# A transformer block with quantised feed-forward: short paths of both weight groups in one run of the programs, and the second group's conversions on ScalarE

## The edit

GpSimd no longer converts the second group (m from 4 on). ScalarE does, one tile behind g_hi of each of pieces 4 to 10, with a semaphore of its own. Two looks move from after the last head's results to before them. The two branches of TensorE and VectorE become nested: the short path stands first, and the second group's branch stands inside each path of the first, with VectorE's last results inside too.

```diff
@@ -778,7 +779,10 @@
             def gate_up(i, general):
                 m, t0, t1 = PIECES[i]
                 g, half = group_of(m), t0 // HALF
-                pe.wait_ge(whi_done, m + 1)
+                if g == 0:
+                    pe.wait_ge(whi_done, m + 1)
+                else:
+                    pe.wait_ge(whi_late_done, m - EARLY + 1)
                 if i in (0, EARLY):
 
                     for w in range(2):
...
@@ -849,13 +853,20 @@
                         if what == "down" and i < FIRST_OF_SECOND:
                             down_lo(i)
 
-            for g in range(2):
+            def from_group(g):
+
+                if g == 2:
+                    return
                 pe.wait_ge(flag_known, g + 1)
-                with pe.If(pe.value_load(big_flag[0:1, g:g + 1]) != 0):
+                with pe.If(pe.value_load(big_flag[0:1, g:g + 1]) == 0):
+                    feed_forward(g, False)
+                    from_group(g + 1)
+                with pe.Else():
                     feed_forward(g, True)
-                with pe.Else():
-                    feed_forward(g, False)
+                    from_group(g + 1)
                 pe.end_ifs()
+
+            from_group(0)
 
         @block.scalar
         def _(act):
...
@@ -947,6 +958,12 @@
                 act.activation(square_out[m >= LOOKS_BEFORE_WO][:, :, :], w_raw[m][:, :, :], ACT.Square,
                                accum_out=squares[:, m:m + 1])\
                     .then_inc(looked, 1)
+
+            def zero_point(m):
+
+                act.wait_ge(looked, m + 1)
+                act.activation(w_ff[m][:, :, :], w_raw[m][:, :, :], ACT.Copy, bias=-ZERO_POINT, scale=1.0)\
+                    .then_inc(whi_late_done, 1)
 
 
             act.wait_ge(const_ready, 1)
...
@@ -981,6 +998,8 @@
 
             LOOK_AT = {1: (0, 1), 3: (2,), 5: (3,), 7: (4,)}
             LOOK_PIECES = {EARLY - 1: MT - 2, EARLY: MT - 1}
+            ZERO_PIECES = {EARLY: EARLY, EARLY + 1: EARLY + 1, EARLY + 2: EARLY + 2, EARLY + 3: EARLY + 3,
+                           FIRST_OF_SECOND: EARLY + 4, FIRST_OF_SECOND + 1: EARLY + 5, FIRST_OF_SECOND + 2: EARLY + 6}
             for h in range(H):
                 if h < H - 1:
                     exps(h + 1, 0)
...
@@ -1008,6 +1027,8 @@
                     look(m)
                 if h in FILL:
                     proj_hi(*FILL[h])
+            look(EARLY + 1)
+            look(EARLY + 2)
             lower_half(H - 1)
             result_hi(PAIRS - 1)
 
...
@@ -1044,8 +1065,6 @@
                         .then_inc(h2_hi_done[0], 1)
 
 
-            look(EARLY + 1)
-            look(EARLY + 2)
             act.wait_ge(gate_mm, 2)
             act.activation(gate_b[:, :], PJ, ACT.Copy).then_inc(gate_done, 1)
             take_x1()
...
@@ -1074,6 +1093,8 @@
                 act.activation(ring(g_hi, i), g32[:, t0:t1], ACT.Copy).then_inc(ghi_done, 1)
                 if i in LOOK_PIECES:
                     look(LOOK_PIECES[i])
+                if i in ZERO_PIECES:
+                    zero_point(ZERO_PIECES[i])
 
         @block.vector
         def _(dve):
...
@@ -1418,7 +1439,10 @@
 
                 n = m - GROUPS[g][0]
                 dve.wait_ge(raw_loaded[g][n % RAW_RING], 16 * (n // RAW_RING + 1))
-                dve.wait_ge(whi_done, m + 1)
+                if g == 0:
+                    dve.wait_ge(whi_done, m + 1)
+                else:
+                    dve.wait_ge(whi_late_done, m - EARLY + 1)
                 if m >= LO_RING:
 
                     dve.wait_ge(d_done, last_piece(m - LO_RING) + 1)
...
@@ -1476,19 +1500,28 @@
                     if i == FIRST_OF_SECOND - 3:
                         group_flag(1)
 
-            for g in range(2):
+            def rest_of_results():
+                for s in range(1, ST):
+                    result(s)
+                    if s >= ST // 2:
+                        dve.wait_ge(y_gated, s + 1)
+                        dve.tensor_tensor(xr[:, s, :], xr[:, s, :], t32[:, s, :], ALU.add).then_inc(y_last, 1)
+
+            def from_group(g):
+
+                if g == 2:
+                    rest_of_results()
+                    return
                 dve.wait_ge(flag_known, g + 1)
-                with dve.If(dve.value_load(big_flag[0:1, g:g + 1]) != 0):
+                with dve.If(dve.value_load(big_flag[0:1, g:g + 1]) == 0):
+                    feed_forward(g, False)
+                    from_group(g + 1)
+                with dve.Else():
                     feed_forward(g, True)
-                with dve.Else():
-                    feed_forward(g, False)
+                    from_group(g + 1)
                 dve.end_ifs()
 
-            for s in range(1, ST):
-                result(s)
-                if s >= ST // 2:
-                    dve.wait_ge(y_gated, s + 1)
-                    dve.tensor_tensor(xr[:, s, :], xr[:, s, :], t32[:, s, :], ALU.add).then_inc(y_last, 1)
+            from_group(0)
 
         @block.gpsimd
         def _(pool):
...
@@ -1597,8 +1630,6 @@
             second_lo(0)
             inv_root(slice(2, 4), 2)
             second_lo(1)
-            for m in GROUPS[1]:
-                zero_point(m)
             for s in range(ST // 2):
 
                 pool.wait_ge(y_gated, s + 1)
```

More of the change, by code:

```diff
@@ L335, in adaln_block @@
         whi_done = sem("whi_done")
+        whi_late_done = sem("whi_late_done")
         raw_loaded = [[sem(f"raw{g}_{i}_loaded") for i in range(RAW_RING)] for g in range(2)]
```

## The program it belongs to

```python
def _qlinear(x, wq, scale):
    W = (wq.astype(jnp.float32) - ZERO_POINT) * scale[:, None]      # ZERO_POINT = 128
    return jnp.einsum('bsd,hd->bsh', x, W)

h = _layernorm(x) * (1 + ca) + sa
x = x + ga * attention(h)                # 8 heads of 64, softmax over 512 keys
h = _layernorm(x) * (1 + cb) + sb
gate = silu(_qlinear(h, wq_gate, s_gate))                           # hidden size 1408
up = _qlinear(h, wq_up, s_up)
x = x + gb * _qlinear(gate * up, wq_down, s_down)
```

## Baseline

| what | value |
|---|---|
| time, 3 runs | 221.46 us (221.45 to 221.61) |
| profiled execution, its own time | 222.29 us |
| its span on the slowest core | 220.5 us (the eight cores: 212.4 to 220.5) |
| TensorE / VectorE / ScalarE / GpSimd busy | 86% / 68% / 50% / 43% |
| chain from 140 us: L802, L821 and L827 (TensorE), issue | 46.3%, 10.2%, 9.9%, 8.5% |
| granted clock 150 to 156, 156 to 162, 172 to 178, 178 to 214 us | 1.00, 0.72, 0.59, 1.00 |
| L947 ScalarE look, 128x1536 | x11, mean 1481 ns |
| L1546 GpSimd conversion, 128x1536 | x11, median 1496 ns, last start 161.6 us |
| second flag written by VectorE | at 164.00 us |
| TensorE before down of piece 2 (L827, 152.37 us) | 0.83 us idle, for g_lo of VectorE |
| ScalarE before the last c (L915, 125.59 us) | 3.77 us idle |

### Profiler output for the unedited kernel

How to read it: one execution, slowest core, us unless ns; L and a number is a source line. 1 busy time by engine, 2 the same in 40 slices (tenths; PEclk the granted TensorE clock), 3 DMA queues, 4 the chain that set the end, 5 groups by cost and what they waited for, 6 DMA issues and landing times.

```text
span 220.5 us, 2782 instructions; the slowest of 8 cores (212.4 to 220.5 us)
## 1 busy us (share of the span) xinstructions
PE 189.1 (86%) x994; PEld 157.8 (72%) x994; DVE 149.1 (68%) x256; ACT 110.7 (50%) x215; POOL 93.8 (43%) x84
## 2 busy tenths in 40 slices
PE   6939699999999469989999498897794899999990
PEld 6839588888887348767866376795793688889970
DVE  2496898977899146799988857889853033333485
ACT  2001978752688565999997265762451022223320
POOL 5169606490338563779979401409920000000021
PEclk9966999999999958999999979999699599999997
DMA  6999999213899970579970000000000000000004
GB/s 77 298 318 314 326 302 273 61 41 86 192 244 176 286 163 0 130 231 303 305 318 0 3 0 3 6 0 3 0 0 9 3 0 0 0 0 3 0 0 190
DMA packets 10899, 25.71 MB, mean 117 GB/s; under 512 B 1280, under 2 KB 1280, under 8 KB 10880
## 3 DMA queue, kind: packets, MB, share of 16 engines
q1 hardware_dynamic: 10880, 25.45, 41.0%
HBM read 20.47 MB, written 1.05 MB: 98 GB/s over the span
## 4 chain that ended last, share of the span: by engine, by line
PE 55%; DVE 19%; DMA 9%; ACT 5%; issue 5%; SPq 3%; POOL 2%; DVEq 0%; ACTq 0%
PE banks L802 17%; PE banks L504 7%; DMA k_lo_own<-k_lo 5%; PE banks L580 5%; PE banks L821 4%; DMA wmod_stage<-wmod 4%; PE banks L827 4%; PE banks L599 3%; PE banks L554 3%; DVE pt_lo L1190 3%; PE banks L540 2%; PE banks L541 2%; PE banks L514 2%; PE banks L649 2%; ACT pt_hi L908 1%
## 5 line engine op out<-in xcount | busy, mean ns | idle before, releaser
L1515 POOL TENSOR_TENSOR pr<-pr,rinv 128x512 f32<-128x512 f32 x30 | 32.1, 1093 | 20.1 <-DVE rinv L1186 19.9
L802 PE MATMUL banks<-h_hi,w_ff 128*128 128x256 f32 (+1 forms) x136 | 28.6, 335 | 5.1 <-issue 3.6
L802 PE MATMUL banks<-h_lo,w_ff 128*128 128x256 f32 (+1 forms) x136 | 28.0, 331 | 2.0 <-DVE h_lo L1402 2.0
L802 PEld LDWEIGHTS banks<-h_hi,w_ff 128*128 128x128 f32 x136 | 22.7, 204 | 8.3 <-issue 6.1
L802 PEld LDWEIGHTS banks<-h_lo,w_ff 128*128 128x128 f32 x136 | 22.4, 205 | 4.1 <-DVE h_lo L1402 2.2
L1445 DVE SCALAR_TENSOR_TENSOR a_sb<-tanh_sb,banks 128x256 f32<-128x256 f32 (+1 forms) x17 | 8.5, 500 | 24.6 <-ACT tanh_sb L1061 23.9
L1605 POOL TENSOR_TENSOR xr<-xr,t 128x512 f32<-128x512 f32 x2 | 2.6, 1334 | 50.3 <-DVE t L1436 50.3
L1190 DVE TENSOR_TENSOR pt_lo<-banks,pt_hi 128x512 fp32r<-128x512 f32 x32 | 20.9, 682 | 4.4 <-ACT pt_hi L908 4.4
L902 ACT ACTIVATE pr<-banks,negmax 128x512 f32<-128x512 f32 x32 | 22.1, 697 | 3.4 <-DVE negmax L1181 3.2
L908 ACT ACTIVATE pt_hi<-banks 128x512 fp32r<-128x512 f32 x32 | 18.8, 608 | 8.7 <-PE banks L554 8.7
L1061 ACT ACTIVATE tanh_sb<-banks,sg_half 128x256 f32<-128x256 f32 (+1 forms) x17 | 9.1, 535 | 24.8 <-PE banks L802 24.7
(11 more groups left out here) (145 smaller groups left out, 412.2 us busy)
## 6 DMA issues: line engine op xcount, KB each, us to landing
w_raw<-w_ffn SPq DMA_DIRECT2D x11, 768.0 KB, 14.0
wmod_stage<-wmod SPq DMA_DIRECT2D x4, 1024.0 KB, 15.8
wmod_stage<-wmod SPq DMA_DIRECT2D x4, 512.0 KB, 9.5
kt<-k_hi SPq DMA_DIRECT2D x12, 128.0 KB, 2.3
xr<-x SPq DMA_DIRECT2D x4, 256.0 KB, 5.6
wq_stage<-w_q SPq DMA_DIRECT2D x2, 512.0 KB, 12.1
wk_stage<-w_k SPq DMA_DIRECT2D x2, 512.0 KB, 14.5
wv_stage<-w_v SPq DMA_DIRECT2D x2, 512.0 KB, 13.8
```

What stands on the lines that cost most here:

```text
L802: mm = pe.matmul(bank, lhs, (h2_lo if part == 1 else h2_hi)[:, k, t0:t1], start=(n == 0), stop=(n == KT * parts - 1))
L1515: pool.tensor_tensor(row_, row_, rinv[:, h % 2, st:st + 1].to_broadcast([P, S]), ALU.mult)\
```

## Expected

The prediction took TensorE to bound the stage, with waits along it except where another engine holds it up. Gains of 4 plus 5 less 2, about 7 us, gave 214.3 us, range 211.3 to 217.6.

## On the chip

Change in run time: -4.7%.

The changed kernel takes 211.56 us (median of 4 runs, 210.06 to 212.71) beside 221.54 us before: the ratio is 0.953, with a 95% interval of 0.945 to 0.961, so it is faster by some 10 us. Executions in which the cores of one die ran at a lower granted clock are left out of every time here, and where fewer than three are left no ratio is given. The profiled execution took 210.06 us, its slowest core, core 7, 208.3 us, and the eight cores 204.2 to 208.3 us.

What follows compares the result with a forecast made beforehand.

Steps and rivals of the forecast that it cites:

- The branch: TensorE's branch into the second group: idle 1.55 and 2.55 us plus slow matmuls, near 6.3 us, about 5 expected back.
- The 1.3 us held back for reading the flag: At the second group's branch, about 5 of near 6.3 us come back; reading the flag stays.
- The collision: GpSimd's seven second-group conversions stretch VectorE's h_lo and g_lo; TensorE waits 2.00 and 0.83 us; near 4 us should go.
- its clock term: After TensorE's waits for h_lo and g_lo its clock falls to 0.72, which costs about 1 us more.
- ScalarE's price: Conversions on ScalarE delay later tanh and g_hi; TensorE waits 0.9, 0.5 and 0.6 us, 2 us subtracted.
- The way to a slower time: Untaken branch costs as much as before, late g_hi gaps lower the clock over several pieces: about 223 us; slower 0.04.

## Review

### Why the prediction had both gains right and the price wrong

**The main cause.** The feed-forward took 10.35 us less, 63.3 in place of 73.65 us. The kernel before lost some 11 us in two places, and the change pays 0.8 us elsewhere. At the branch into the second weight group TensorE jumped far over a path that was never taken: gaps of 1.55 and 2.55 us, and the matmuls of piece 8, the group's first, took 5.89 us in place of 3.63 us, together 6.4 us. With that path left empty, so that the jump was short, the feed-forward took 66.9 us in place of 73.65 us. The rest was a collision: seven GpSimd conversions of weights began just as VectorE had to make g_lo and h_lo, the low parts of two operands, for TensorE. With the jump gone and the same conversions on the same engine, only started after h_lo, the feed-forward took 62.7 us; started at the old time it took 68.85 us.

**The branch: right, but sized too small.** The prediction put both gaps down to program that has to be loaded and reckoned 5 us of 6.3 back. All of it came back, and 6.75 us with the empty path. The 1.3 us held back for reading the flag was the error: that read takes 0.3 to 0.5 us in both kernels and is covered by queued matmuls. The picture of one load was also incomplete. A far branch of TensorE takes 3.3 to 3.8 us, of which queued matmuls hid all but 1.0 to 1.5 us; the 2.55 us gap goes with a second load. 32 dead matmuls that only moved the target took it away, with the slow matmuls behind, and shortened the feed-forward by 4.65 us. The Trainium skill (Runtime: NRT & Kernel Launch, Instruction fetch mechanics) says that program is fetched in blocks of 16 KiB one after the other, and that a taken branch to outside the blocks held waits for a fetch. The trace agrees for TensorE: the instruction queue q8 moved 0.20 MB in 12 packets, some 17 KB each, and a near taken branch cost 0.22 us. The packets of the other instruction queue, q14, are about half as large, 0.06 MB in 7.

**The collision: right, its clock term too small.** The waits of 0.83 us for g_lo and 2.00 us for h_lo went, as forecast. The slower clock behind them had been put at 1 us. These are two lines of the chain of waits of the kernel before, the matmuls behind the wait for h_lo and a later run of the same kind:

```profile
155.57 5.11 PE banks L802 x28
...
161.61 1.90 PE banks L802 x16
```

At the pace of the second, 0.119 us each, the 28 matmuls would take 3.33 us, so the term is 1.8 us. VectorE's two h_lo took 3.28 us under a conversion and 0.75 us without; the 1.28 us that the prediction set beside the 3.28 held a pause between two of 0.41 us. In the same stretch a_sb, a VectorE instruction with one operand in PSUM, kept its 0.41 us. The Trainium skill (SBUF — State Buffer, Who interferes with whom) says that a VectorE instruction with two SBUF inputs contends with a GpSimd instruction that reads SBUF, while ScalarE has ports of its own. The trace agrees on both: g_lo and h_lo, with two such inputs, went from 0.41 to 1.69 us, and beside ScalarE's conversions g_lo took 0.43 us.

**ScalarE's price: the step that failed.** The prediction subtracted 2 us, waits of TensorE of 0.9 us for the second flag and 0.5 and 0.6 us for g_hi, the high part of the product, of pieces 5 and 7. A conversion did take 1.47 us on ScalarE, as forecast. But the flag was written at 157.43, 0.6 us before TensorE ran out of matmuls at 158.02, which just covered the reading of it; and TensorE wanted g_hi of piece 5 at 157.10, which had been ready since 156.61. Only the last wait came: 0.26 us idle, and the eight down matmuls around it took 2.21 us in place of 1.84 us, in all 0.4 us. The three waits had been chained by laying durations end to end, with ScalarE placed too late against TensorE. It is 1.6 us of the miss.

**The end of the program: put at nothing.** The prediction moved the path that is not taken behind the one that is and reckoned nothing for the jump that must still pass it at the end. TensorE's takes 3.26 us there. No engine waits for it, but its program loads meet the store of the result, and the last part of the store landed 5.5 us after its issue in place of 2.2 us. From the end of VectorE's last instruction to the end of the span 4.2 us pass in place of 2.5 us, the median of eight cores, and 5.9 in place of 2.6 us on the slowest. All four kernels with the short path first show this, and none of the other four. That the program loads hold up the store is inferred from this and from their meeting in time.

**The sum.** The terms of the feed-forward as they measured are 6.4 us for the branch and 4.6 us for the collision (0.83 + 2.00 + 1.8), less 0.4 us for a wait on h_lo in piece 0 that TensorE now reaches earlier and 0.4 us for g_hi: 10.2 us, beside 10.35 us measured and about 7 us forecast. Outside the feed-forward 1.2 us of earlier start stand against the 1.7 us at the end; neither was forecast, and it is luck that they nearly cancel. The predicted 214.3 us was 2.7 us too high. The median, 211.56 us, is just inside the range of 211.3 to 217.6 us; by the ratio, 0.953 times 221.46, it is 211.1 us and just outside. The way to a slower time that the prediction named, a branch that costs as much untaken, did not occur: 0.06 to 0.10 us.

**What the two parts do to each other.** The nested branches alone took 4.8 us off the feed-forward and the conversions on ScalarE alone 3.55 us, 8.35 of 10.35 us. With the branches alone TensorE came sooner to a slow VectorE and its wait for g_lo grew from 0.83 to 2.17 us. With the conversions alone the flag came only 0.8 us before TensorE ran dry, in place of 3.3 us, and the first gap grew from 1.55 to 3.04 us. Adding up the parts one by one would have undersold the whole.

### What to carry to other kernels

Put the path that is run straight behind its branch, and nest the next test into it, so that the program runs on without a far jump; the jump then stands at the end of the program, and here the store of the result landed later for it. Look for the branch by its source line in the trace, as TensorE's branch has its duration there even when the page only says "issue". An engine's idle time behind a branch may depend on where the target falls in the program, so one that comes or goes after an unrelated edit is suspect of that. Before moving GpSimd work off GpSimd, try to start it after VectorE's two-input instructions that someone waits for: here that did as well.

### What was not expected of the hardware

- The place of a jump's target alone was worth 4.65 us: 32 matmuls that never ran moved it, and a gap of 2.55 us and the matmuls at half the clock behind it went.
- VectorE took the same far-looking branches in 0.06 to 0.07 us in the kernel before, where TensorE took 3.4 to 3.8 us, and its nesting bought nothing that the trace shows. But its jumps are not free at every distance, and its branch's own record doesn't show the price. In the changed kernel its last jump, over everything behind the short paths, starts at 201.7 and is recorded with some 0.05 us; VectorE's next instruction starts at 206.3, 3.9 us after the work before the jump had ended:

```profile
L1516 DVEq COMPARE_BRANCH  x3: 43/51/55, 140.3 to 201.7; - x3
```

```profile
L111 DVEq DRAIN  x1: 23/23/23, 206.3 to 206.3; - x1
```

- After a single gap of 1.3 us, and on another core of 1.8 us, TensorE's matmuls ran at full speed when the order of the paths was turned; in the kernel before, after 1.55 us, one matmul and 2.55 us more, those of the next piece ran at a granted clock of 0.50, the level of 1.2 GHz, from 172 to 176 us, and at 1.00 from 177 us on, for a price of 2.3 us beside the 4.1 us of the gaps:

```profile
172.00:174.00 2.00, 2.00 (x5) 1.59 (x5) 0.00 (x0) 0.00 (x0) 0.00 (x0) 0.50 0.00 0
174.00:176.00 2.00, 2.00 (x6) 1.58 (x5) 0.00 (x0) 0.00 (x0) 0.00 (x0) 0.50 0.03 8
...
177.00:178.00 1.00, 1.00 (x6) 0.82 (x5) 0.00 (x0) 0.11 (x1) 0.00 (x0) 1.00 0.00 0
```

- With a far jump at the very end, behind all matmuls, the program ended 1.7 us later on the median core, as far as the profiles show because its program loads and the store of the result met.
